# Value products of attention grouped: steps 1 to 3 and 6 to 8 of a unit in one run each, on one core

**Trace summary.** One profiled execution on the slowest core, in us unless ns is written; L12 is line 12 of the kernel. 1 busy time (PEld: TensorE's weight loads), 2 busy tenths in 40 slices (PEclk: granted clock), 3 DMA queues, 4 the chain that ended last, 5 costly groups with the idle time before them and its releaser, 6 DMA issues. The chain is left out here.

```text
span 966.2 us, 19079 instructions
## 1 busy us (share of the span) xinstructions
PE 942.9 (98%) x6068; PEld 526.2 (54%) x6068; DVE 738.7 (76%) x1835; ACT 463.9 (48%) x648; POOL 357.6 (37%) x475
## 2 busy tenths in 40 slices
PE   9999899999999999999999899999999999999996
PEld 5555433334344333433433256666665799947996
DVE  5889899999999899999996566666666467576564
ACT  2553466666766676677666722211212232364321
POOL 8995242222222222212222324333444233333334
PEclk9999999999999999999999999999999999999999
DMA  8797444446665464855621187333316232222321
GB/s 305 191 256 206 67 67 57 57 62 89 94 100 73 58 102 54 121 74 77 141 35 13 13 266 222 112 83 88 88 50 221 74 85 80 70 57 76 99 68 45
DMA packets 174815, 98.97 MB, mean 102 GB/s; under 512 B 132480, under 2 KB 161408, under 8 KB 171520
## 3 DMA queue, kind: packets, MB, share of 16 engines
q1 hardware_dynamic: 161344, 71.85, 39.0%
q10 hardware_dynamic: 8576, 12.58, 3.9%
q0 software_dynamic: 4800, 13.38, 3.7%
HBM read 65.05 MB, written 32.31 MB: 101 GB/s over the span
## 5 line engine op out<-in xcount | busy, mean ns | idle before, releaser
L1092 ACT ACTIVATE probs<-scores_ps 128x1024 f32<-128x1024 f32 (+3 forms) x384 | 289.7, 807 | 111.3 <-PE scores_ps L1033 108.5
L302 DVE TENSOR_REDUCE maxima<-max_ps 128x1 f32<-128x512 f32 (+2 forms) x352 | 227.1, 681 | 24.7 <-PE max_ps L260 18.6
L260 PE MATMUL max_ps<-k_stack,q_stack 96*128 96x512 bf16 (+3 forms) x768 | 221.7, 329 | 3.9 <-DVE maxima L297 1.1
L1171 POOL TENSOR_SCALAR_AFFINE_SELECT probs<-probs 128x512 f32<-128x512 f32 x128 | 81.3, 636 | 303.2 <-ACT probs L1092 302.4
L1033 PE MATMUL scores_ps<-q_stack,k_stack 99*128 99x512 bf16 (+3 forms) x768 | 182.6, 326 | 2.9 <-ACT probs L1092 1.3
L1053 PE MATMUL out_ps<-probs,v_ones 128*32 128x512 f32 (+3 forms) x1536 | 163.6, 498 | 3.5 <-POOL probs L1171 3.0
L260 PEld LDWEIGHTS max_ps<-k_stack,q_stack 96*128 96x128 bf16 x768 | 74.0, 96 | 156.7 <-DVE maxima L302 60.6
L297 DVE CUSTOM_DVE_ANT_0 masked_out<-max_ps,mask_wide 128x384 bf16<-128x384 f32 (+1 forms) x256 | 149.7, 620 | 11.6 <-PE max_ps L260 7.1
L1559 ACT ACTIVATE silu<-gate_ps 128x512 f32<-128x512 f32 x68 | 40.6, 597 | 211.8 <-PE gate_ps L1460 111.3
L1033 PEld LDWEIGHTS scores_ps<-q_stack,k_stack 99*128 99x128 bf16 x768 | 66.9, 98 | 65.2 <-ACT probs L1092 15.6
L1921 POOL DMA_INDIRECT out<-out_t,target_i x36 | 45.5, 1263 | 88.7 <-DVE out_t L1851 88.7
(11 more groups left out here) (210 smaller groups left out, 1244.0 us busy)
## 6 DMA issues: line engine op xcount, KB each, us to landing
k_stack<-k_parts SPq DMA_DIRECT2D x96, 128.0 KB, 4.3
q_stack<-q_parts SPq DMA_DIRECT2D x96, 128.0 KB, 7.2
q_parts<-parts SPq DMA_DIRECT2D x32, 192.0 KB, 3.2
k_parts<-parts SPq DMA_DIRECT2D x32, 192.0 KB, 3.2
sums_in<-expert_sums SPq DMA_DIRECT2D x31, 136.0 KB, 2.1
heads_rows<-heads_out SPq DMA_DIRECT2D x128, 32.0 KB, 1.9
res<-in_x SPq DMA_DIRECT2D x8, 512.0 KB, 4.6
heads_in<-heads_rows SPq DMA_DIRECT2D x64, 64.0 KB, 3.2
```

The lines of the kernel that those rows point to most:

```text
L260: last = nc.tensor.matmul(part, self.q_stack[:ROWS, u.slot, h0 + k, t * P:(t + 1) * P], self.k_stack[:ROWS, u.slot, h0 + k, chunk * BLOCK: ...
L302: nc.vector.tensor_reduce(self.maxima[:, u.slot, chunk, h0:h0 + heads, t], self.bank("piece", u.i, n)[:, :heads * keys].rearrange("p (h k) ...
L1092: nc.scalar.activation(probs[:, s % RING, 2 * pair:2 * pair + 2, n0:], scores_ps[:, pair, :, n0:], ACT.Exp).then_inc(exp_done, 1)
L1171: nc.gpsimd.affine_select(out=tile, in_=tile, compare_op=ALU.is_ge, fill=0.0, base=0, pattern=[[0, GROUP], [1, P]], channel_multiplier=-1) ...
```

**Timings so far.**

| what | value |
|---|---|
| time, median of 3 runs | 968.11 us (967.55 to 968.16) |
| span of the profiled execution | 966.2 us |
| PE busy | 942.9 us (98%) |
| DVE busy | 738.7 us (76%) |
| ACT busy | 463.9 us (48%) |
| POOL busy | 357.6 us (37%) |
| granted TensorE clock, 120 to 480 us | 1.00 |

**Computes.**

```python
Q = split_heads(jnp.einsum('bsd,od->bso', x, Wq))       # K and V likewise
Q = _apply_rope(Q, cos, sin)                            # K likewise
logits = jnp.einsum('bhnd,bhmd->bhnm', Q, K) * scale
logits = jnp.where(causal, logits, -jnp.inf)
probs = jax.nn.softmax(logits, axis=-1)
attn = jnp.einsum('bhnm,bhmd->bhnd', probs, V)
attn = attn.swapaxes(-3, -2).reshape(*x.shape[:-1], D)
return jnp.einsum('bsd,od->bso', attn, Wo)
...
x = _layernorm(x + _L0_attn_ref(x, ...), axis=-1)
x = _layernorm(x + _L0_ffn_ref(x, ...), axis=-1)
```

**Change tried.** The value products of steps 1, 2 and 3 are all made in step 4, and those of 6, 7 and 8 in step 9, so steps 2, 3, 7 and 8 hold none; the others are made one step behind, as before. The three rotating buffers become one area of 1,792 columns a head, in which each step has its own place (`PROB_AT`) and each exponential waits for the value product that last read its place (`PROB_AFTER`). The weights in `attend_plan` follow the new places of the value products, so some pieces move to other slots. The number, shapes and operands of all matmuls, exponentials and reductions stay.

```diff
+VALUES_AT = [[11], [0], [], [], [1, 2, 3], [4], [5], [], [], [6, 7, 8], [9], [10]]
+
+PROB_COLS = 3 * BLOCK + 2 * P
+PROB_AT = [0, BLOCK, 3 * BLOCK, BLOCK + P, 2 * BLOCK, 0, BLOCK, 3 * BLOCK, BLOCK + 3 * P, 0, 2 * BLOCK, BLOCK]
+PROB_AFTER = [-2, 0, -4, 0, -1, 1, 4, 3, 4, 6, 5, 9]
@@ attend_plan
     for s in range(len(steps)):
-        work += [width[s], 2 * width[s], width[s - 1]]
+        work += [width[s], 2 * width[s], sum(width[k] for k in VALUES_AT[s])]
@@ attend
+    def columns(s):
+        return slice(PROB_AT[s], PROB_AT[s] + BLOCK - steps[s][2])
...
-        probs = b.sb("probs", [P, RING, GROUP, BLOCK])
+        probs = b.sb("probs", [P, GROUP, PROB_COLS])
@@ times_v
                     last = nc.tensor.matmul(out_ps[32 * h:32 * h + 32, n0:], v_ones[:, u.slot, mt, h],
-                                            probs[:, s % RING, h, n0:], start=(mt == 0), stop=last_of_chunk)
+                                            probs[:, h, columns(s)], start=(mt == 0), stop=last_of_chunk)
@@ step of TensorE
-                    times_v(behind, (s - 1) % STEPS)
+                    for k in VALUES_AT[s]:
+                        times_v(behind, k)
                     m.find_max(pe, ahead, places[3 * s + 2])
@@ exp
-                wait(act, pv_done, STEPS * u.i + s - 2)
+                wait(act, pv_done, STEPS * u.i + PROB_AFTER[s])
...
-                    nc.scalar.activation(probs[:, s % RING, 2 * pair:2 * pair + 2, n0:],
+                    nc.scalar.activation(probs[:, 2 * pair:2 * pair + 2, columns(s)],
                                          scores_ps[:, pair, :, n0:], ACT.Exp).then_inc(exp_done, 1)
@@ drop_later_keys
-                tile = probs[:, s % RING, :, n0:n0 + P]
+                tile = probs[:, :, PROB_AT[s]:PROB_AT[s] + P]
```

**Effect.** Slower: a run takes 0.68% more time than it did.

The kernel after takes 974.75 us (median; 974.52 to 975.09) against 968.13 us of the kernel before in the same comparison: 1.0068 times as long, 95% interval 1.0053 to 1.0082. It is 0.7% slower, and outside the forecast range. The profiled executions differ by as much: spans of 966.2 and 972.8 us.

The account below looks back on a forecast made before the run. TensorE was taken to bound attention: two triples a unit save 1.0 us, over about 14 units at most 14 us; less 45%, about 8 us remain, giving 960.5 us, range 953 to 968.5.

Parts of the forecast that it names:

- saving of turns: Around runs of value products: 0.15 us fixed and about 0.10 us ahead of each run; grouping saves 1.0 us a unit.
- price of the waits: In steps 2, 3, 7 and 8 TensorE outpaces VectorE and waits for exponentials; 45% taken off, about 8 us remain.
- strongest way to the other side: VectorE idle in long runs, TensorE waiting in bare steps: 1.3 us a unit against 1.0, near 972 us; slower: 0.16.
- One reading: In attention, 18 copies of the output in 250 us, two a unit, gave about 27.6 us a unit.
- places of the exponentials: In the exponentials' buffer, places wait for value products made long before, and were claimed to cost nothing.

**Why the prediction was wrong.**

It forecast 960.5 us from 968.1 (range 953 to 968.5) and the kernel takes 974.75 us, 0.7% slower than before.

**The saving of turns was right.** The forecast took 0.15 us behind and 0.10 us ahead of each run of value products, and 1.0 us a unit for four runs less. Measured, the time around these runs fell from 2.96 to 2.04 us a unit, by 0.93, and a run of three steps takes 1.43 us. No gap came back between the steps inside a run.

**The step that failed is the price of the waits.** The forecast named them (the steps without value products pass faster than VectorE reduces and ScalarE exponentiates) and took off 45% of the saving for them, 0.45 us a unit. They cost 1.32 us a unit, 140% of the measured saving: 0.94 us more ahead of the scores, where TensorE waits for exponentials, and 0.38 us more ahead of the pieces and the transpose, where it waits for VectorE. That is the main cause: 0.93 us saved and 1.32 us of new waits lengthen the mean unit from 27.95 to 28.34 us, and fourteen units by 5.5 us. The sentence on the strongest way to the other side, 1.3 us a unit against 1.0 and 972 us, had the mechanism and its size; it was taken for the unlikely case, and it was the case. The kernel came out 2.8 us above even that; unit 14 alone lost 3.0 us in the profile.

One reading was off without harm: 18 copies of the output in 250 us make a unit of 27.8 us, not 27.6, and the transposes give 27.94. The sum does not use it.

**Why the waits took all of it.** A unit has two halves. From the transpose of the maxima in step 9 to the start of step 2 VectorE has gaps, 1.6 of 12.3 us before the change (mean of eight units), and TensorE sets the pace. From step 2 to the transpose VectorE works nearly without a gap, 0.6 us idle in 15.6 us, and most of the narrow steps lie there. In that half a shorter TensorE sequence mostly arrives earlier at a wait. In the kernel after VectorE needs 9.80 us for the last stretch to the transpose, and 9.80 us again with half of the exponentials of four steps left out. The group of 6 to 8 is worse than neutral: it takes the products of steps 6 and 7 out of VectorE's half and puts them behind the transpose, into TensorE's. Within the unit step 11 starts 1.52 us later than before, and by the next transpose only 1.15 us of this is won back, while VectorE stands idle for 1.14 us behind the long run. With only steps 1 to 3 grouped the unit took 27.99 us, so 0.32 of the 0.37 us belong to the second group.

**The evidence for two limits.** With half of the exponentials of four steps left out the score waits fell by 0.75 us a unit, and the kernel became no faster: 977.57 us, and 28.53 us a unit against 28.31. With half of the keys left out of VectorE's reductions in steps 2 to 8 it took 967.15 us and 27.75 us a unit. Both together gave 959.02 us and 27.07 us, 0.59 us a unit below the ungrouped kernel with the same lighter VectorE (963.47 us, 27.66 us). Either engine alone is enough to hide the saving: with VectorE lighter in both, the grouped kernel's unit is 27.75 us and the ungrouped one's 27.66.

**A term that was missing: the clock.** The forecast had no term for it. In the profile of the kernel after TensorE had half its clock from 523.5 to 530.3 us, behind two microseconds (521 to 523) in which it worked 0.72 us, and unit 14 took 32.87 us in place of 29.90, nearly half of the difference of the spans. Eight matmuls there take 3.71 us from start to start of the next, against 1.92 us at the full clock, and the run of three steps behind them 2.21 us against 1.43: 2.6 us together. With the products of steps 6 to 8 of that one unit put back the clock stayed full there and the kernel took 972.32 us. That the grouping by itself makes the clock fall is not shown: with only steps 1 to 3 grouped it fell as well, and with both groups but the pieces in their slots of before it did not. How much of the timed loss is the clock stays open. Three of the four timed runs of the kernel after had the mean granted clock of the profile, 0.994; the fourth had 0.997 and took as long, 974.68 us. The kernel before is not free of it: in one comparison three of its 17 runs had 0.994 and took 969.7 to 970.0 us, those with 0.998 took 967.0 to 967.7.

**The places of the exponentials cost nothing**, as forecast, as far as the traces show: what the scores wait for is the exponentials of the step before, and the exponentials wait for scores (110.7 of their 113.9 us of idle time). No run changed the places alone.

**What to carry to other kernels.**

A turn that one engine is spared is worth something only in the stretch where that engine sets the pace; cut the period into stretches by which engine has gaps, before counting the turns over the whole of it. When work is grouped, look at the steps that it leaves: they must still be long enough for the other engines' share. The group should not stand right behind a point where those engines hand over: here the long run behind the transpose left VectorE idle for 1.14 us. An average of 92% busy on a second engine, with a queue of three banks between, was a limit here and not a reserve.

**What the runs showed of the hardware that was not expected.**

- A small VectorE maximum of 128x16 with two inputs took 0.17 us with no GpSimd instruction beside it (the ungrouped kernel with VectorE lighter). Where a GpSimd copy or zeroing was under way when it began, it ended 0.02 to 0.03 us behind the end of that instruction in 108 of 109 such units of the nine traces: 0.19 us long in the kernel after, 0.27 us in the kernel before, and 0.43 us with half of the exponentials of four steps left out, where the copy had begun 0.21 us ahead of it. In that last kernel the unit was 0.23 us longer than after, as much as the maximum was. That the copy is the cause was not tested by moving it alone.
- TensorE's granted clock fell in places where nearly the same work let it stand elsewhere. Before, it worked 2.41 of the 4 us from 518 to 522 us and kept 1.00; with steps 1 to 3 grouped it worked 2.36 us there and had 0.60 in the next 4 us. From 96 to 104 us, where the work is nearly the same in both, the kernel before fell to 0.61 and the kernel after stayed at 1.00. In unit 14 of the kernel after the fall lasted 6.8 us and cost some 2.6 us. The Trainium skill, TensorE: Matmul & The Clock Gate, section What's actually happening, describes two levels, 1.2 and 2.4 GHz, between which a monitor of recent activity switches; the two times of the same eight matmuls, 3.71 and 1.92 us to the start of the next, agree with a factor of two.
